# A two-branch expert layer: the gate applied behind the matmuls instead of ahead of them

**Profile.** The page is one execution under the profiler, slowest core; times in us unless marked ns, Lnnn a source line. Parts: engine busy times, 40 slices in busy tenths (PEclk is TensorE's granted clock), DMA queues, the critical chain, the costliest instruction groups (busy, mean ns, idle before and its releaser), DMA issues.

```text
span 142.9 us, 4847 instructions; the slowest of 8 cores (138.6 to 142.9 us)
## 1 busy us (share of the span) xinstructions
PE 121.4 (85%) x1971; PEld 89.3 (63%) x1971; DVE 102.9 (72%) x257; ACT 66.2 (46%) x141; POOL 90.9 (64%) x110
## 2 busy tenths in 40 slices
PE   6599999879999999998998984799589998898900
PEld 2254556557677777666875773588368987787700
DVE  6759988986998889849779462447955886697252
ACT  3213554452446566477334632489375543453100
POOL 8935598479886698996994339762832567540030
PEclk9959999999999999999999999999999999999996
DMA  4602638532221113220000274247203333341002
GB/s 125 184 3 31 138 62 194 71 76 60 62 58 28 49 46 70 57 60 5 0 5 7 32 122 73 73 87 138 73 5 147 52 103 116 103 106 48 0 0 73
DMA packets 12874, 9.79 MB, mean 69 GB/s; under 512 B 6562, under 2 KB 10404, under 8 KB 12852
## 3 DMA queue, kind: packets, MB, share of 16 engines
q1 hardware_dynamic: 12420, 9.28, 28.1%
q10 hardware_dynamic: 432, 0.20, 0.6%
HBM read 7.77 MB, written 0.56 MB: 58 GB/s over the span
## 4 chain that ended last, share of the span: by engine, by line
PE 38%; DVE 20%; POOL 13%; issue 11%; DMA 10%; ACT 5%; POOLq 1%; SPq 0%; DVEq 0%; ACTq 0%
PE bank_b L532 12%; PE bank_o L532 9%; PE bank_kv L532 9%; DMA gate_b<-gate_dram 8%; POOL xe L481 6%; PE bank_a L532 4%; POOL maxmask L437 3%; DVE q_hl L1103 2%; DVE rowmax L1014 2%; DVE bq_row L953 2%; DVE qbd_bf L1109 2%; DMA rows_in_sb<-in_bq 2%; PE bank_kv L568 2%; DVE better L1090 2%; DVE xn_sb L1059 1%
## 5 line engine op out<-in xcount | busy, mean ns | idle before, releaser
L437 POOL TENSOR_TENSOR maxmask<-rowmax,mask 128x512 bf16<-128x512 f32 x28 | 28.7, 1046 | 10.5 <-issue 6.0
L481 POOL TENSOR_TENSOR xe<-xt_sb,gate_b 128x512 f32<-128x512 f32 x16 | 21.2, 1330 | 21.4 <-DMA gate_b<-gate_dram 21.4
L852 ACT ACTIVATE probs<-bank_b 128x512 f32<-128x512 f32 x32 | 17.5, 595 | 11.9 <-PE bank_b L532 11.9
L1014 DVE TENSOR_REDUCE rowmax<-bank_a 128x4 f32<-128x512 f32 x32 | 20.5, 681 | 1.2 <-PE bank_a L532 1.0
L532 PE MATMUL bank_kv<-w_sb,qbd_bf 128*128 128x128 f32 x144 | 19.4, 278 | 1.9 <-DVE qbd_bf L1109 1.9
L532 PEld LDWEIGHTS bank_kv<-w_sb,qbd_bf 128*128 128x128 f32 x144 | 18.4, 191 | 4.2 <-DVE qbd_bf L1109 3.0
L1103 DVE TENSOR_TENSOR q_hl<-xe,q_hl 128x512 fp32r<-128x512 f32 x14 | 12.5, 894 | 5.9 <-ACT q_hl L892 5.9
L532 PE MATMUL bank_b<-qbd_hl,kt_hi 32*128 32x256 f32 x128 | 16.1, 327 | 0.7 <-issue 0.4
L892 ACT ACTIVATE q_hl<-xe 128x512 fp32r<-128x512 f32 x16 | 10.0, 628 | 13.6 <-POOL xe L481 11.4
L532 PE MATMUL bank_b<-q_hl,w_hi 128*128 128x512 f32 x36 | 11.9, 412 | 1.7 <-DVE q_hl L1103 1.7
L532 PE MATMUL bank_a<-q_hl,w_hi 128*128 128x512 f32 x36 | 12.0, 413 | 1.4 <-DVE q_hl L1103 1.4
(11 more groups left out here) (140 smaller groups left out, 287.3 us busy)
## 6 DMA issues: line engine op xcount, KB each, us to landing
gate_b<-gate_dram SPq DMA_DIRECT2D x16, 256.0 KB, 3.9
gate_b<-in_w SPq DMA_DIRECT2D x6, 192.0 KB, 3.3
qbd_hl<-q_hl SPq DMA_DIRECT2D x8, 112.0 KB, 2.3
w_sb<-in_w SPq DMA_DIRECT2D x3, 192.0 KB, 2.8
xt_sb<-in_x_t SPq DMA_DIRECT2D x2, 256.0 KB, 4.4
xn_sb<-in_x SPq DMA_DIRECT2D x2, 256.0 KB, 3.6
out_y<-xn_sb SPq DMA_DIRECT2D x4, 128.0 KB, 1.9
table<-in_consts SPq DMA_DIRECT2D x1, 386.0 KB, 5.6
```

The lines of the kernel that those rows point to most:

```text
L437: pool.tensor_tensor(maxmask[:, i % 2, g], rowmax[:, i % 2, g].unsqueeze(2).to_broadcast([P, PAIRS, P]), mask_of(s, k).unsqueeze(1).to_bro ...
L481: pool.tensor_tensor(x_of(n), x1t[:, u, :], gate_b[u][:, ORDER[e], :], ALU.mult).then_inc(xe_ready, 1)
L852: act.activation(probs[:, i % 2, PER_BANK * g:PER_BANK * (g + 1)].rearrange("p h q -> p (h q)"), bank_b[g][:], ACT.Exp, scale=SCALE).then_ ...
L1014: dve.tensor_reduce(rowmax[:, i % 2, g], bank_a[g][:].rearrange("p (a j) -> p a j", a=PAIRS), AX_X, ALU.max).then_inc(max_ready, 1)
```

**Timings so far.**

| | before |
|---|---|
| time, median of 3 | 145.32 us (143.98 to 149.32) |
| profiled execution | 145.0 us, span of the slowest core 142.9 |
| spans of the cores | 138.6 to 142.9 us |
| TensorE / VectorE busy | 121.4 us (85%) / 102.9 (72%) |
| GpSimd / ScalarE busy | 90.9 us (64%) / 66.2 (46%) |
| feed-forward stage, first up to last down | about 81.4 to 135.5 us of the span |

**Task.**

```python
x = layernorm(x + attention(x))        # 16 heads of 8, the 64 keys of highest score
scores = softmax(x @ gate_w.T); top_scores, sel = top_k(scores, 2)
for e in range(8):                     # xe = x * score where e is chosen, else 0
    h = silu(xe @ w1[e]) * (xe @ w3[e])
    out_routed += where(chosen_e, h @ w2[e], 0)
shared = silu(x @ w1s) * (x @ w3s) @ w2s
x = layernorm(x + shared + out_routed)
```

**Patch.** Because xe @ w is (x @ w) times the score of the token, and the tokens are columns of the bank, the product with the gate can come behind the up matmuls. Now x is split once for a unit; VectorE multiplies each branch by the gate as it reads the bank (`gate_up`, `up_part`), ScalarE's Silu reads the gated branch, and GpSimd multiplies the two (VectorE for the last expert). TensorE's order becomes up(n, 0), down(n - 2), up(n, 1). Unit 0's gates are computed one attention turn sooner. ScalarE instead of VectorE copies the biases at the start, and the last norm is taken by halves, with the last tile's on ScalarE.

```diff
+            def up(n, w):
+                e, u = ORDER[n % NE], n // NE
...
+                elif w == 0:
+                    wait(pe, silu_done, n - 1)
                 else:
-                    pe.wait_ge(hid_ready, n - 1)
...
+                    wait(pe, scaled_ready, n - 1)
+                if n % NE == 0 and w == 0:
+                    pe.wait_ge(x_lo_ready, u + 1)
+                hi, lo = x_hi[:, u, :], x_lo[:, u, :]
+                bank_, done = banks_of(n)[w], (g_done, u_done)[w]
+                mm(bank_[:], w_hi[:, w, e, :], hi, stop=False)
+                mm(bank_[:], w_hi[:, w, e, :], lo, start=False, stop=False)
+                mm(bank_[:], w_lo[:, w, e, :], hi, start=False).then_inc(done, 1)
...
-            up(0)
+            up(0, 0)
+            up(0, 1)
+            up(1, 0)
             values(TURNS - 1)
             project_out(0, TILES - 1)
+            up(1, 1)
             down(0)
             project_out(1, TILES - 1)
-            up(1)
-            for n in range(N_UP):
-                if 2 <= n + 1 < N_UP:
-                    up(n + 1)
-                if n == 2:
+            for n in range(2, N_UP):
+                up(n, 0)
+                if n == 4:
                     turn_x1(1)
-                if n:
-                    down(n)
-                if n == 2:
+                if n == 7:
+                    turn_gates(1)
+                if n > 2:
+                    down(n - 2)
+                if n == 4:
                     gate_logits(1)
-                if n == 4:
-                    turn_gates(1)
+                up(n, 1)
+            down(N_UP - 2)
+            down(N_UP - 1)
```

VectorE, GpSimd and ScalarE, an expert:

```diff
+            def gate_up(n):
+
+                dve.wait_ge(gate_in[n // NE][ORDER[n % NE]], 16)
+                dve.wait_ge(g_done, n + 1)
+                dve.tensor_tensor(gated[:, n % 2, :], banks_of(n)[0][:], gate_of(n), ALU.mult).then_inc(gated_ready, 1)
+
+            def up_part(n):
+
+                dve.wait_ge(u_done, n + 1)
+                wait(dve, hid_ready, n - 1)
+                if n % NE:
+                    dve.tensor_tensor(up_x[:, n % 2, :], banks_of(n)[1][:], gate_of(n), ALU.mult).then_inc(scaled_ready, 1)
+                else:
+                    dve.tensor_copy(up_x[:, n % 2, :], banks_of(n)[1][:]).then_inc(scaled_ready, 1)
...
-            def scale_x(n):
...
+            def hidden(n):
+
+                pool.wait_ge(silu_done, n + 1)
+                pool.wait_ge(scaled_ready, n + 1)
+                pool.tensor_tensor(hid[:, n % 2, :], silu_g[:, n % 2, :], up_x[:, n % 2, :], ALU.mult).then_inc(hid_ready, 1)
...
-                act.activation(silu_g[:, n % 2], banks_of(n)[0][:], ACT.Silu).then_inc(silu_done, 1)
+                act.activation(silu_g[:, n % 2], gated[:, n % 2] if n % NE else banks_of(n)[0][:], ACT.Silu).then_inc(silu_done, 1)
```

The start and the end:

```diff
+            act.activation(in_rows(bq_row[:]), by_head_dim(rows_in_sb[:, 0:C]), ACT.Copy).then_inc(bq_row_ready, 1)
+            act.wait_ge(bias_done, 1)
+            act.activation(in_rows(bias_all[:, 0:C]), by_head_dim(bank_b[1][:, 0:C]), ACT.Copy).then_inc(bias_ready, 1)
+            act.activation(bias_all[:, C:KVS], bank_b[1][:, C:KVS], ACT.Copy).then_inc(bias_ready, 1)
...
             norm2_moments(1)
-            norm2(1)
+            norm2(1, range(UT // 2), UNITS)
+            shift2(UT - 1)
+            norm2(1, range(UT // 2, UT - 1), UNITS + 1)
```

More of the change, by code:

```diff
@@ L209, in post_ln_layer @@
         w_in = arrivals[:, 0:n_in].rearrange("p (w e h) -> p w e h", w=2, e=NE)
-        xe = sb("xe", [P, 2, UTOK])
+        gated = sb("gated", [P, 2, UTOK])
+        up_x = sb("up_x", [P, 2, UTOK])
         halves_of_x = q_hl[:].rearrange("p s k v q -> p s (k v q)").rearrange("p s (w t) -> p s w t", w=2)
@@ L263, in post_ln_layer @@
         ahead_ready = sem("ahead_ready")
+        shift2_ready, y_act_ready = sem("shift2_ready"), sem("y_act_ready")
         gate_step, lsub_ready, gate_ready = sem("gate_step"), sem("lsub_ready"), sem("gate_ready")
-        hid_ready, x_lo_ready = sem("hid_ready"), [sem("x_lo_ready0"), sem("x_lo_ready1")]
+        hid_ready, x_lo_ready = sem("hid_ready"), sem("x_lo_ready")
         z2_ready, stats2_done, mv2_ready, y_ready = sem("z2_ready"), sem("stats2_done"), sem("mv2_ready"), sem("y_ready")
@@ L272, in post_ln_layer @@
         var_done, rstd_ready, less_ready = sem("var_done"), sem("rstd_ready"), sem("less_ready")
-        var2_done, rstd2_ready, xe_ready = sem("var2_done"), sem("rstd2_ready"), sem("xe_ready")
+        var2_done, rstd2_ready = sem("var2_done"), sem("rstd2_ready")
+        gated_ready, scaled_ready = sem("gated_ready"), sem("scaled_ready")
         GROUP = P // GRP
@@ L286, in post_ln_layer @@
         w2_in = sem("w2_in")
-        BY_POOL = (0, 1, 6)
+        BY_DVE = (N_UP - 1,)
         WARM = (8, 1, 3, 4, 3)
@@ L331, in mask_of, with ffn_bank @@
             return mask0 if k == 0 else mask[:, s, k - 1, :]
+        def ffn_bank(u, t):
+            return bank_m if u == 1 and t >= UT // 2 else bank_kv[u]
         def turned_bank(u):
@@ L336, in logit_bank, with routed, gate_of, store @@
         def logit_bank(u):
-            return bank_kv[1] if u == 0 else bank_m
+            return turned_bank(u)
         def banks_of(n):
             return bank_a if n % 2 == 0 else bank_b
-        def x_of(n):
-            return x1t[:, n // NE, :] if n % NE == 0 else xe[:, n % 2, :]
+        def routed(n):
+            return n - n // NE
+        def gate_of(n):
+            return gate_b[n // NE][:, ORDER[n % NE], :]
+        def store(eng, u, tiles):
+            half = TILES // UNITS
+            s, at_ = tiles[0] // half, half * u + tiles[0] % half
+            eng.dma_start(out[s].rearrange("(t p) c -> p t c", p=P)[:, at_:at_ + len(tiles), :],
+                          y_sb[:, u, tiles[0]:tiles[-1] + 1, :]).then_inc(y_out, 16)
         block = ctx.enter_context(nc.Block())
@@ L391, in _ @@
                 for e in range(EXPERTS):
-                    wait(sp, xe_ready, EXPERTS * u + e - 1 if e > 1 else 0)
+                    wait(sp, gated_ready, EXPERTS * u + e - 1 if e > 1 else 0)
                     sp.dma_start(gate_b[u][:, e, :], gate_dram[u, e].partition_broadcast(P)).then_inc(gate_in[u][e], 16)
[L395 to L402, removed]
+            for part, (u, tiles) in enumerate([(0, [0, 1]), (0, [2, 3]), (1, [0, 1]), (1, [2])]):
+                sp.wait_ge(y_ready, part + 1)
+                store(sp, u, tiles)
+            sp.wait_ge(y_out, 16 * 5)
         @block.gpsimd
@@ L472, in gates_compare, with lower_x @@
                 pool.tensor_tensor(ahead_by[:], other, own, ALU.subtract).then_inc(ahead_ready, 1)
-            def scale_x(n):
[L475 to L486, removed]
+            def hidden(n):
+                pool.wait_ge(silu_done, n + 1)
+                pool.wait_ge(scaled_ready, n + 1)
+                pool.tensor_tensor(hid[:, n % 2, :], silu_g[:, n % 2, :], up_x[:, n % 2, :], ALU.mult).then_inc(hid_ready, 1)
+            def lower_x(u):
+                pool.wait_ge(x_hi_ready, u + 1)
+                pool.tensor_tensor(x_lo[:, u, :], x1t[:, u, :], x_hi[:, u, :], ALU.subtract).then_inc(x_lo_ready, 1)
             pool.wait_ge(table_in, 16)
@@ L500, in _ @@
                     shift1(0)
-                if i == 14:
+                if i == 13:
                     gates_compare(0)
@@ L516, in _ @@
             for n in range(N_UP):
-                if n == 3:
+                if n == 2:
                     inverse_deviation(1, 0, mv_ready, UT, var_done, rstd_ready)
                     shift1(1)
-                if n == NE + 4:
+                if n == NE + 5:
                     inverse_deviation(0, 1, mv2_ready, 1, var2_done, rstd2_ready)
[L522 to L527, removed]
+                if n not in BY_DVE:
+                    hidden(n)
+            for h, of in enumerate([slice(0, UT // 2), slice(UT // 2, UT)]):
+                pool.wait_ge(mv2_ready, UNITS + h)
+                pool.tensor_tensor(var[:, 1, of], mv[:, 1, of, 1], eps[:, of], ALU.add).then_inc(var2_done, 1)
+                pool.wait_ge(var2_done, UNITS + h)
+                pool.tensor_tensor(rstd[:, 1, of], var[:, 1, of], minus_half[:, of], ALU.pow).then_inc(rstd2_ready, 1)
         @block.tensor
@@ L544, in turn_rows, with turn_bq @@
                 mm(bank_b[1][:, 0:KVS], ones_row[:], rows_in_sb[:, C:C + KVS]).then_inc(bias_done, 1)
+            def turn_bq():
                 pe.wait_ge(bq_row_ready, 1)
@@ L694, in gate_logits @@
                     pe.wait_ge(x1t_ready, u + 1)
-                    pe.wait_ge(mask_ready, nth(SEQS - 1, NCAND))
                 else:
@@ L709, in turn_gates @@
                 last.then_inc(gatet_done, 1)
-            def up(n):
-                e = ORDER[n % NE]
-                if n == 0:
+            def up(n, w):
+                e, u = ORDER[n % NE], n // NE
+                if n == 0 and w == 0:
```

(154 more changed lines are left out.)

**Outcome.** New time over old: 1.038, so slower.

The changed kernel took 152.01 us (median of 4 runs, 150.26 to 153.42), the kernel before 145.44 beside it: 1.038 times as long, 95% interval 1.023 to 1.053. It is slower; 140.5 was forecast.

A forecast was written before the change was run, and what follows sets the result against it. TensorE, with gaps, was taken to bound the kernel where the change acts. Savings of 3.5 us (feed-forward), 0.8 (head) and 0.8 (tail) from 145.3 gave about 140.3; the prediction was 140.5 us, range 137.5 to 143.5.

The forecast's parts named there:

- Two reads of banks, a Silu and a product, all under 2.5 us, so TensorE sets the pace: Feed-forward stage, per expert: VectorE reads about 0.69 us each, Silu 0.6, GpSimd multiplication 1.3, all under TensorE's 2.5 us.
- TensorE needs 2.5 us an expert; 4 of its 5 idle us come back: Feed-forward stage, 54 us: 18 experts take 45, other work 4, idle about 5; 4 regained, about 0.5 lost at the end.
- Unit 0's gates a turn earlier move work between turns, about zero: Attention turns: computing unit 0's gates a turn earlier only moves work between turns, with an effect of about zero.
- The head gives 0.8 us: Kernel start: ScalarE does bq_row and bias copies in about 0.4 us each, query weights behind them; about 0.8 us saved.
- The tail gives 0.8 us: After the last matmul, 7.4 us: halves overlap sums and rstd and shorten last norms and stores; about 0.8 us saved.
- The way named for a slower outcome: Feed-forward: GpSimd's multiplication at 1.6 us or more and unit 1's table loads stall experts 0.4 us; 148.5 us, chance 0.05.

**Why the prediction was wrong.**

The forecast was 140.5 us, faster; the change measured 152.01 against 145.44. Two orders in VectorE's program cost about 11 us together (6.8 in the feed-forward stage, 4.4 in the attention turns), and hid gains that were there.

**The main cause: VectorE reads the banks in the wrong order.** In the changed loop VectorE gates the first branch of expert n + 1 before it reads the second branch of expert n. The second branch is complete one up group earlier, but waits behind the gating: VectorE idled 1.57 us, the last 0.8 of them with work ready, and the read came 1.4 us late. GpSimd's product (1.3 us) and the down matmuls follow late, and down, up, up, gating, read, product make a loop of 5.42 us for two experts, where the matmuls alone take 4.54. With these two calls exchanged and nothing else, the feed-forward stage fell from 55.4 to 48.6 us and the time to 143.95 us. With the order left and the product on VectorE, the stage was 50.6.

**Two reads of banks, a Silu and a product, all under 2.5 us, so TensorE sets the pace.** This step failed. It compares each engine's busy time with TensorE's and says nothing about how late a result comes. Busy times were right (0.69, 0.63, 1.31 us); the loop through all of them was never added up, nor were VectorE's calls put in order along it.

**TensorE needs 2.5 us an expert; 4 of its 5 idle us come back.** Mis-sized. The terms given for one expert, 1.6 and 1.05 to 1.16 us, add up to 2.65 or more and not 2.5, and they count overlaps twice. Unblocked it needs 2.27 us an expert, and the kernel before shows that pace where its downs stand 2.26 us apart with no wait. With 2.27 in the same sum (18 experts, and 4 us of other work, of 54) TensorE idled about 9 us of the stage before, not 5; that is an estimate. Once the order was mended the stage was 3.2 us shorter than before, against 3.5 forecast for it. That the 3.5 came near with both of its terms off is luck in part. Gating behind the matmuls does what was said of it: TensorE waits for no gate transfer, and with both orders right its own matmuls are the whole chain over eight of the 18 experts.

**Unit 0's gates a turn earlier move work between turns, about zero.** This step failed too, by 4.4 us. VectorE's ranking and weighing came to stand ahead of its normalise of turn 11. At turn 14 TensorE has an output projection in its order that needs just that, and it waited 3.15 us. Behind that wait the clock granted to TensorE fell on every core. One turn later, where the chain stood before, TensorE's order has no projection. The move made alone in the kernel before lengthened the attention turns from 66.1 to 70.4 us and the time to 147.82 us; undone alone in the changed kernel it brought them back to 66.2, and the time was 146.46 us. With only the ranking and weighing back at their turn the attention turns took 67.1 us.

**The head gives 0.8 us.** It gave nothing that shows. The 2.66 us copy became 0.43 us, but ScalarE then waited 1.76 us for the query weights on the slowest core. The median first row maxima were at 12.7 us before and at 12.3 to 13.7 in the six kernels with the new head; between the cores of one execution they differ by 2.7 to 3.8 us.

**The tail gives 0.8 us.** Mis-sized: from the last down to the end it is 5.9 us instead of 7.4, a gain of 1.5.

**The way named for a slower outcome** was a GpSimd product slowed to 1.6 us or more and the table loads of unit 1's gates. The product stayed at 1.31 us, so that was not the way. The stall it put on each expert, 0.4 us, is what came (2.71 us an expert against 2.27), by the order and not by the product's price. Its sum is also wrong: 18 stalls are 7.2 us, and the 148.5 comes out only with the 4 us of gain kept; with them lost, as it says, it is 151.5.

With both orders right the same change takes 139.84 us, 0.969 times the kernel before (0.955 to 0.983): the number forecast, for a kernel that the diff wasn't. That it lies so near is luck in part: the tail gave 0.7 us more than forecast and the head nothing.

**What to carry to other kernels.**

When work moves from ahead of the matmuls to behind them, write each in-order engine's calls in the order in which their inputs become complete, and add up the loop from one down matmul to the next through every engine, beside the busy times. A move "one turn sooner" is not free because the engine has room on average: look for what stands behind it in that engine's program, and for the turn in which another engine needs exactly that. A releaser in a chain is inferred; count which instance the program waits for before it is believed.

**What the runs showed of the hardware.**

**Small VectorE operations end with GpSimd's large one.** In the changed kernel two operations on 128x32 values took 0.98 and 1.19 us; in the kernel before, with no GpSimd work over them, they took 0.19 us each (core 2, timeline):

```profile
76.04 0.19 DVE L1098 SCALAR_TENSOR_TENSOR picked<-rank,lexp 128x32 f32<-128x32 f32 x1
76.26 0.19 DVE L1099 TENSOR_TENSOR gate<-picked,linv 128x32 f32<-128x32 f32 x1
```

The first ended at 70.90 as GpSimd's operation ended at 70.86, the second at 72.13 and 72.07. The two are 1.8 us longer than in the kernel before, and they stand in the path of the 3.15 us wait; what the wait would be without that was not run. The kernel before shows the same in unit 1: there the first of the two took 0.89 us, ending at 103.27 (core 2) as GpSimd's operation ended at 103.22. VectorE's reads of a bank with one input in SBUF kept 0.69 us while GpSimd's product ran (core 4, at 127.82 and 133.26). The Trainium skill, "SBUF — State Buffer", section "SBUF: two separate sides", says that VectorE with two SBUF inputs and GpSimd hold one pair of ports in turn, each for a whole instruction; the trace agrees.

**The clock answered to the wait.** Core 3, windows of 4 us, the changed kernel (columns: window, us, busy of PE, PEld, DVE, ACT, POOL, granted clock, DMA share, GB/s):

```profile
68.00:72.00 4.00, 3.02 (x98) 2.30 (x97) 3.83 (x8) 1.90 (x4) 3.79 (x5) 1.00 0.02 4
72.00:76.00 4.00, 1.65 (x10) 0.98 (x14) 3.86 (x10) 0.08 (x1) 1.77 (x2) 0.71 0.00 0
76.00:80.00 4.00, 3.84 (x90) 3.15 (x91) 0.97 (x4) 0.59 (x1) 1.05 (x2) 0.50 0.17 38
80.00:84.00 4.00, 3.91 (x80) 3.25 (x81) 2.07 (x4) 1.09 (x2) 2.03 (x2) 0.50 0.30 101
84.00:88.00 4.00, 4.00 (x80) 3.44 (x81) 0.34 (x1) 2.37 (x3) 0.00 (x0) 0.58 0.01 4
```

In the kernel before the same core had 1.00 in all of these. Core 3's attention turns took 72.9 us, core 0's 70.2; between 72 and 84 us the clock fell below 1.00 on every core, to 0.50 (1.2 GHz, the lower of its two levels) in whole windows on 3, 4 and 7. From the projection that waited to the last attention logits it is 7.1 us on every core of the kernel before, and 7.6 to 10.5 after, 10.5 on core 3. The other three kernels with this wait took 7.5 to 9.0 us there. So the wait costs more than its 3.15 us, by 0.4 to 3.4 us from core to core. With the gates back at their turn it was 7.1 us again and the clock stayed at 1.00; the attention turns took 66.1 to 66.2 us on every core.
